# Where the turned queries of a cross-attention loop are evicted, and when their terms are made

### Which function is being tuned?

```python
# x 16x64x512, ctx 16x1601x128, 8 kv heads, 4 query heads for each, head size 16
xq = layernorm(x).reshape(b, s, 8, 4, 16)
xk = ctx.reshape(b, t, 8, 16)
scores = jnp.einsum('bsgrd,btgd->bgrst', xq, xk) / math.sqrt(16)
scores = scores + mask
probs = softmax(scores, axis=-1)
x = x + jnp.einsum('bgrst,btgd->bsgrd', probs, xv).reshape(b, s, 512)   # xv = xk
x = x + latent_attention(layernorm(x))
x = x + ffn(x)
```

### Which lines change?

VectorE evicts the turned queries, behind the second maximum of the even step and ahead of the normalisation of a later task, where ScalarE did it among its exponentials. ScalarE makes one bfloat16 copy of the normalised queries (`q_high`) and writes the terms, both at the end of odd steps behind the exponentials, where one cast stood before them. GpSimd makes the two subtractions of a task behind both moves of an odd step, and each task is normalised four steps before its turn. The statistics of the later tokens are finished by VectorE before the first step, not after its scores. In the first transfers the stores of the split keys go ahead of the mask, the first queries ahead of two of three key parts, and the values behind the keys of the second step. The loops of TensorE, VectorE and ScalarE are cut at the same steps: eight rounds with tasks, six steps unrolled, and the rest without.

```diff
 TASKS = PAIRS * QUARTERS
-TASK_LOOPS = (TASKS - QUARTERS - 1) // 3
...
                 load_tiles(1)
                 load_tiles(2)
+                for q in range(3):
+                    store_first(q)
                 for half in range(2):
                     sp.dma_start(maskrow[half * SEQ:(half + 1) * SEQ, :], mask).then_inc(mask_in, 16)
-                for q in range(3):
-                    store_first(q)
-                for j in range(2):
-                    load_v(sp, j, j, True)
-                for nq in (1, 2, 3):
+                load_rows(0, 1)
+                sp.wait_ge(ev_act, 1)
+                load_queries(sp, 0, 0, 0)
+                for nq in (2, 3):
                     load_rows(0, nq)
-                sp.wait_ge(ev_act, 2)
-                sp.wait_ge(ev_dve, 2)
-                load_queries(sp, 0, 0, 0)
...
+        def task_at(i, ahead=0):
+
+            n = (i + ahead) // 2 + 1
+            return n if (i + ahead) % 2 == 0 and QUARTERS <= n < TASKS else None
...
             def rest(n):
-                pool.wait_ge(q_first, n - QUARTERS + 1)
+                pool.wait_ge(q_highed, n - QUARTERS + 1)
+                wait_count(pool, q_ready, n - QUARTERS)
                 carry_wait(pool, carrier)
-                g.tensor_tensor(rest_h, norm_h, q_terms[:, :, 0, :], ALU.subtract).then_inc(q_rested, 1)
+                g.tensor_tensor(rest_h, norm_h, high_h, ALU.subtract).then_inc(q_rested, 1)
             def last_term(n):
                 pool.wait_ge(q_second, n - QUARTERS + 1)
                 carry_wait(pool, carrier)
                 g.tensor_tensor(q_terms[:, :, 5, :], rest_h, q_terms[:, :, 3, :], ALU.subtract).then_inc(q_ready, 1)
...
-                    if u in tasks and u % 2 == 1:
+                    if u in finished:
                         last_term(QUARTERS * b + (u + 3) // 2)
+                    if u in opened:
+                        rest(QUARTERS * b + (u + 5) // 2)
...
-                if task is not None:
-                    norm_queries(task)
+                if taken is not None:
+                    take_queries(taken)
+                if normed is not None:
+                    norm_queries(normed)
...
             def norm_queries(n):
-                wait_count(dve, q_ready, n - QUARTERS)
+                wait_count(dve, q_rested, n - QUARTERS)
...
-                step(i, i, (i - 5) // 2, task=task_at(i + 2))
-                if i == 0:
-                    finish_stats()
-                    dve.wait_ge(q_stats, 2)
...
+            def take_queries(n):
+                dve.wait_ge(q_turned, n - QUARTERS + 1)
+                v.tensor_copy(q_stackT[:, bass.ds(n, 1)].rearrange("p o b h s -> p h (o b) s"),
+                              q_ps.rearrange("p h (b s) -> p h b s", b=2)).then_inc(q_evac, 1)
...
+            def steps_unrolled(which):
+                for i in which:
+                    step(i, i, (i - 5) // 2, taken=task_at(i), normed=task_at(i, 4))
...
+            finish_stats()
+            dve.wait_ge(q_stats, 2)
+            steps_unrolled(range(FIRST_STEPS))
...
-            def first_terms(n):
+            def high(n):
                 act.wait_ge(q_normed, n - QUARTERS + 1)
-                a.copy(q_terms[:, :, 0:3, :], repeated(norm_h, 3)).then_inc(q_first, 1)
-
-            def second_terms(n):
+                wait_count(act, q_second, n - QUARTERS)
+                a.copy(q_high[:], q_norm[:]).then_inc(q_highed, 1)
+
+            def terms(n):
+                wait_count(act, q_turned, n - QUARTERS)
+                a.copy(q_terms[:, :, 0:3, :], repeated(high_h, 3))
                 act.wait_ge(q_rested, n - QUARTERS + 1)
                 a.copy(q_terms[:, :, 3:5, :], repeated(rest_h, 2)).then_inc(q_second, 1)
...
                     if known(k - 1):
-                        for chunk in range(TAIL):
-                            exp(i - 1, k - 1, chunk)
-                    if task is not None:
-                        take_queries(task)
-                    if known(k - 1):
-                        for chunk in range(TAIL, CHUNKS):
+                        for chunk in range(CHUNKS):
                             exp(i - 1, k - 1, chunk)
                 else:
-                    if task is not None:
-                        first_terms(task)
                     if known(k - 1):
                         for chunk in range(5):
                             exp(i - 1, k - 1, chunk)
-                    if task is not None:
-                        second_terms(task)
+                    if made is not None:
+                        terms(made)
+                    if opened is not None:
+                        high(opened)
                     if known(k - 4):
                         norm(pair, (k - 5) // 2 % 3, reused)
...
+            def steps_unrolled(which):
+                for i in which:
+                    step(i, i, (i - 4 - i % 2) // 2, 16 * ((i - 5) // 6), made=task_at(i, 1), opened=task_at(i, 3))
```

More of the change, by code:

```diff
@@ L61 @@
 TASKS = PAIRS * QUARTERS
-TASK_LOOPS = (TASKS - QUARTERS - 1) // 3
+TASK_LOOPS = 8
+PLAIN_STEPS = FIRST_STEPS + STEP_UNITS * TASK_LOOPS + STEP_UNITS
 def wait_count(eng, sem, value):
@@ L1319, in phase_cross_attention @@
         q_terms = sb("q_terms", [P, 2 * REP, NTERM, HD], BF16)
+        q_high = sb("q_high", [P, P], BF16)
         scores = ps("scores", [P, 4, 512])
@@ L1334, in phase_cross_attention, with shifted_task @@
         q_chain, q_stats, q_turned = sem("q_chain"), sem("q_stats"), sem("q_turned")
[L1335 to L1340, removed]
+        q_normed, q_highed, q_rested, q_second, q_ready = (
+            sem(name) for name in ("q_normed", "q_highed", "q_rested", "q_second", "q_terms_ready"))
+        def task_at(i, ahead=0):
+            n = (i + ahead) // 2 + 1
+            return n if (i + ahead) % 2 == 0 and QUARTERS <= n < TASKS else None
+        def shifted_task(n, m):
+            return None if n is None else STEP_UNITS // 2 * m + n
+        task_loop = range(TASK_LOOPS)
+        plain_loop = range(TASK_LOOPS + 1, (NI - FIRST_STEPS) // STEP_UNITS)
+        between = range(PLAIN_STEPS - STEP_UNITS, PLAIN_STEPS)
+        high_h = q_high[:].rearrange("p (h d) -> p h d", d=HD)
         norm_h = q_norm[:].rearrange("p (h d) -> p h d", d=HD)
@@ L1381, in last_term, with batch @@
                 g.tensor_tensor(q_terms[:, :, 5, :], rest_h, q_terms[:, :, 3, :], ALU.subtract).then_inc(q_ready, 1)
-            def batch(b, x_tile=None, parts=True, more=True, tasks=()):
+            def batch(b, x_tile=None, parts=True, more=True, finished=(), opened=()):
                 for u in range(KV_HEADS):
@@ L1387, in batch @@
                     move(n, 2 * u % 4)
-                    if u in tasks and u % 2 == 1:
-                        rest(QUARTERS * b + (u + 3) // 2)
                     move(n + 1, (2 * u + 1) % 4)
-                    if u in tasks and u % 2 == 1:
+                    if u in finished:
                         last_term(QUARTERS * b + (u + 3) // 2)
+                    if u in opened:
+                        rest(QUARTERS * b + (u + 5) // 2)
                     for part in ((0,), (1, 2), (3,), (4, 5))[u] if parts and u < 4 else ():
@@ L1400, in batch @@
                         add_x(x_tile)
-            every = range(KV_HEADS)
-            batch(0, tasks=every[5:])
-            batch(1, tasks=every)
+            odd = range(1, KV_HEADS, 2)
+            batch(0, finished=odd[2:], opened=odd[1:])
+            batch(1, finished=odd, opened=odd)
             with pool.Fori(1, 3) as bb:
[L1406 to L1409, removed]
+                batch(2 * bb, bb - 1, finished=odd, opened=odd)
+                batch(2 * bb + 1, finished=odd, opened=odd)
+            batch(6, 2, finished=odd, opened=odd)
+            batch(7, finished=odd[:2], opened=odd[:1])
             with pool.Fori(4, PAIRS - 1) as bb:
@@ L1449, in step @@
                     load_x(b // 2 - 1)
-            for j in range(1, SLOTS):
-                load(sp, 0, j, j, True)
+            load(sp, 0, 1, 1, True)
+            for j in range(2):
+                load_v(sp, j, j, True)
+            load(sp, 0, 2, 2, True)
             for i in range(SLOTS, NI):
@@ L1562, in step, with steps_looped @@
                     back(pair)
[L1564 to L1567, removed]
+            def steps_unrolled(which):
+                for i in which:
+                    step(i, i, 64 * (i // SLOTS) + 64, (i - 3) // 2, task=task_at(i))
+            def steps_looped(which, tasks):
+                with pe.Fori(which.start, which.stop) as m:
                     for k in range(FIRST_STEPS, FIRST_STEPS + STEP_UNITS):
-                        task = task_at(k) if loops.start == 0 else None
                         step(STEP_UNITS * m + k, k, 64 * (STEP_UNITS // SLOTS) * m + 64 * (k // SLOTS) + 64,
-                             STEP_UNITS // 2 * m + (k - 3) // 2, task=None if task is None else 3 * m + task)
```

(63 more changed lines are left out.)

### What did one profiled run look like?

The page is one execution under the profiler, slowest core; times in us unless marked ns, Lnnn a source line. Parts: engine busy times, 40 slices in busy tenths (PEclk is TensorE's granted clock), DMA queues, the critical chain, the costliest instruction groups (busy, mean ns, idle before and its releaser), DMA issues. The chain is left out here.

```text
span 1898.6 us, 46891 instructions
## 1 busy us (share of the span) xinstructions
PE 1813.5 (96%) x16732; PEld 1161.4 (61%) x16732; DVE 1279.8 (67%) x2140; ACT 877.6 (46%) x1881; POOL 682.0 (36%) x742
## 2 busy tenths in 40 slices
PE   3999999999999999998999999999999999999998
PEld 2667676667676677676456556556556556544545
DVE  5666666666666666665367777777777775599875
ACT  2677777776666666665333333333333333221111
POOL 2677877777777777754000000000000000000000
PEclk7999999999999999999999999999999999999999
DMA  5334434333444434332311111111111101000000
GB/s 168 102 114 116 117 93 112 110 112 116 123 123 119 120 108 119 115 90 60 149 35 41 33 33 39 37 33 40 34 33 39 37 28 35 1 0 6 11 11 17
DMA packets 110729, 134.26 MB, mean 71 GB/s; under 512 B 47184, under 2 KB 79824, under 8 KB 110672
## 3 DMA queue, kind: packets, MB, share of 16 engines
q1 hardware_dynamic: 104912, 102.82, 19.2%
q0 software_dynamic: 5760, 30.74, 4.7%
HBM read 99.16 MB, written 28.06 MB: 67 GB/s over the span
## 5 line engine op out<-in xcount | busy, mean ns | idle before, releaser
L1591 DVE CUSTOM_DVE_ANT_0 shift<-scores,maskrow 128x1601 f32<-128x1601 f32 x256 | 467.7, 1827 | 319.8 <-PE scores L1474 319.7
L1682 ACT ACTIVATE probsT<-tring 128x512 f32<-128x512 f32 (+1 forms) x896 | 441.2, 570 | 124.5 <-PE tring L1495 114.9
L1365 POOL TENSOR_SCALAR shift<-shift,negmax 128x1601 f32<-128x1601 f32 x256 | 411.4, 1610 | 222.3 <-DVE negmax L1591 219.0
L525 PE MATMUL rope_ps<-xT,wslot 128*128 128x512 f32 x1024 | 466.2, 598 | 1.8 <-DVE out_ps L624 1.8
L1495 PE MATMUL tring<-ident,shift 128*128 128x128 f32 x3072 | 400.5, 279 | 18.4 <-ACT probsT L1682 10.7
L1495 PEld LDWEIGHTS tring<-ident,shift 128*128 128x128 f32 x3072 | 335.1, 142 | 64.2 <-ACT probsT L1682 35.1
L525 PEld LDWEIGHTS rope_ps<-xT,wslot 128*128 128x128 f32 x1024 | 184.4, 190 | 200.6 <-issue 197.9
L506 POOL COPY vpair<-vnat 64x32 f32 (+1 forms) x256 | 53.5, 209 | 671.9 <-PE out_ps L561 624.2
L1474 PE MATMUL scores<-kslot,qslot 96*128 96x512 bf16 (+1 forms) x1024 | 219.5, 337 | 22.2 <-DMA qslot<-q_stackT 11.9
L725 ACT ACTIVATE aprobs<-aprobs 128x512 f32<-128x512 f32 x128 | 80.6, 630 | 229.1 <-DVE aprobs L655 229.1
L645 DVE COPY qb<-rope_ps 64x512 f32<-64x512 f32 x128 | 88.9, 694 | 144.8 <-PE rope_ps L525 142.2
(11 more groups left out here) (177 smaller groups left out, 1969.6 us busy)
## 6 DMA issues: line engine op xcount, KB each, us to landing
kslot<-kparts_scratch SPq DMA_DIRECT2D x128, 150.1 KB
kparts_scratch<-kpart POOLq DMA_DIRECT2D x45, 400.2 KB, 4.7
wslot<-in_wq_rope SPq DMA_DIRECT2D x64, 256.0 KB, 2.6
vslot<-in_ctx_v SPq DMA_DIRECT2D x128, 110.5 KB, 2.1
kslot<-kparts_scratch SPq DMA_DIRECT2D x128, 100.1 KB
kfull<-in_ctx_kT POOLq DMA_DIRECT2D x15, 800.5 KB, 8.3
kslot<-kparts_scratch SPq DMA_DIRECT2D x128, 50.0 KB
qslot<-q_stackT SPq DMA_DIRECT2D x128, 48.0 KB
```

The source lines that it names most:

```text
L525: last = nc.tensor.matmul(rope_ps[half][:], wslot[s][:, ch, :], xT[:, ch, half * 512:(half + 1) * 512], start=(ch == 0), stop=(ch == DC - 1))
L1365: g.tensor_scalar(shift[j][:, 0:CTX_LEN], shift[j][:, 0:CTX_LEN], -1.0, negmax[:, j:j + 1], ALU.mult, ALU.add).then_inc(moved, 1)
L1591: v.tensor_tensor_reduce(out=shift[j][:, 0:CTX_LEN], in0=sc_flat[:, 0:CTX_LEN], in1=maskrow[:], scale=-1.0, scalar=3.0e38, op0=ALU.add, op ...
L1682: a.activation(dst, src, ACT.Exp).then_inc(exped, 1)
```

### How long did it take before?

| what | before |
|---|---|
| time of the 3 runs, median | 1899.94 us |
| the profiled execution's own time | 1900.15 us |
| its span | 1898.6 us |
| TensorE matmul busy | 1813.5 us (96%) |
| VectorE busy | 1279.8 us (67%) |
| ScalarE busy | 877.6 us (46%) |
| GpSimd busy | 682.0 us (36%) |
| TensorE busy, 210.31 to 435.00 us (task steps) | 212.73 of 224.69 us |
| TensorE busy, 435.00 to 860.00 us | 416.23 of 425.00 us |

### What was predicted before the run?

TensorE was taken to bound the loop in the task steps, with VectorE close behind. The terms 8 - 2 + 10 - 5 = 11 us more gave 1911 us, range 1895 to 1923.

### Did it help?

Run time stayed within half a per cent, up by 0.39%.

The changed kernel took 1906.26 us (median of 20 runs, 1903.53 to 1908.79), the kernel before 1899.05 us (20 runs, 1895.59 to 1903.61) beside it. The ratio is 1.0039, with a 95% interval of 1.0032 to 1.0046: slower by 7.2 us. The span of the profiled execution went from 1898.6 to 1904.6 us.

What follows compares the result with a forecast made beforehand.

Steps and rivals of the forecast that it cites:

- The eviction: End of even task steps: behind VectorE's second maximum, it delays the turn back some 0.3 us, 28 times: 8 us lost.
- The casts moved behind the exponentials: Odd steps: the casts no longer stand before the exponentials, 2 us gained.
- The later normalisation: Task steps: 0.69 us later, GpSimd holds it in 14 more steps, about 1.4 us each; half counted, 10 us lost.
- The price of a long hold: One task step of four: normalisation held through two GpSimd moves, costing some 1.5 us each time, 9 us in all.
- The start: Start-up: statistics before the first score, 3 us gained; first queries' transfer ahead of two key transfers, perhaps 2 us more.

### Why was the prediction right or wrong?

The prediction gave 1911 us in a range of 1895 to 1923, against 1906.26 us measured. The direction was right, and so was the wait for the eviction, which is the main cause of the loss. But the prediction called the later normalisation the larger cost, and there it was wrong. That the total came near is in part luck: a cost of 10 us that was mostly absent stood against forecast gains of 7 us, of which 2 to 3 came.

**The eviction: right, a little too large.** The prediction laid VectorE's 0.686 us eviction behind the maximum that ends the step and found the turn back of the outputs, which must wait for it, 0.3 us later in each of 28 task steps, 8 us in all. The trace after shows the eviction at 0.682 us in all 28, TensorE waiting for it 28 times (18.9 us in all), the turn back 0.73 us after the maximum instead of 0.41, and ordinary pairs of steps, timed from one sum of outputs on VectorE to the next, 0.20 to 0.28 us longer; at 0.28 the 28 tasks would make 7.8 us, an upper estimate. This is the main cause: with the eviction alone put back on ScalarE the changed kernel took 1895.34 us, 10.9 us less than with it on VectorE, and with the eviction alone moved to VectorE the kernel before took 1906.38 us, 7.0 us more, with 6.6 us of it in the 28 task pairs. TensorE's weight loads had indeed waited for ScalarE's exponentials, up to 0.62 us at the end of these steps, and most of that is gone (from 70 to 460 us, 27.0 us in 59 waits before and 6.0 us in 21 after); but the work that followed it was then ready before VectorE was, since VectorE cannot start on the eviction until the maximum is done.

**The casts moved behind the exponentials: mis-sized.** Forecast as 2 us gained. With the eviction back on ScalarE and all else as changed, the 27 pairs of steps from the first sum of outputs to the 28th took 369.67 us against 370.38 before, so the casts, the copy of the high part, GpSimd's new order and the earlier normalisation together bring 0.7 us; the casts alone were not measured. In 22 of the 28 steps before, ScalarE's exponentials waited for TensorE behind the cast anyway, mostly for 0.48 us.

**The later normalisation: the step that failed.** The prediction said that the normalisation, starting 0.69 us later, would find GpSimd's second move running in every task step, and that in two of four a cast following without a gap would hold it on, at about 1.4 us each, of which it counted half, 10 us. The first half came true in two of four steps, 14 in all: 1.35 us instead of 0.34. But the hold ended with the move, ahead of the cast, and VectorE had that time to spare: its next maximum still waited 0.28 us for scores. Putting a short reduction in the normalisation's place left the ordinary pairs at 13.68 us, which shows that these holds cost nothing. The 28 task pairs grew by 9.4 us. Less the 6.6 that the eviction alone makes, 2.8 us are left, and less the estimate of 7.8 only 1.6. They lie where GpSimd held the normalisation for over 3 us, one hold more and slightly longer ones. The two effects are not separate: with the eviction back on ScalarE the 27 pairs lost 9.7 us, 2.2 more than 27 x 0.28, since in four of the seven long cases the normalisation then also got in ahead of GpSimd's DMA issue.

**The price of a long hold: mis-sized too.** The forecast took 1.5 us for each; in the kernel after, the pair with a long hold is 1.8 us longer than an ordinary one. Without any hold a batch row's four pairs fell by 1.0 us only, from 56.5 to 55.5. TensorE still waits 0.56 us there for GpSimd's move, which stands late behind its key splits and a DMA issue, as it waited in the changed kernel beside the hold.

On this the Trainium skill, page "SBUF — State Buffer", section "Who interferes with whom", says that a one-source VectorE operation in a two-port mode and a GpSimd operation exclude each other for whole instructions, while a reduction never contends. The trace agrees in kind: the normalisations from SBUF were held (0.34 to 3.56 us), the 28 reductions put in their place were not (0.271 to 0.283 us), nor the evictions from PSUM (0.682 us each). It differs in length: the hold reached over two GpSimd instructions in seven cases. It differs in order too: the page gives the ports to whoever issues first, but in four of the seven VectorE's record starts 0.28 to 0.29 us before the first of the two moves, and it was held all the same (3.55 to 3.56 us).

**The start: mis-sized.** Forecast as 5 us, 3 for the statistics and 2 for the transfers. The first score started 1.17 us earlier and the first sum of outputs 2.39 us earlier, and the start alone, put into the kernel before, took 1.6 us off (1899.36 to 1897.73). VectorE's maximum behind the statistics did start 3.5 us sooner, but the one after it then waited 3.20 us for TensorE, which was turning the first scores at half clock: a gap in one engine's row is worth only what the next engine had left to spare.

The two traces add up to 9.4 - 2.4 - 0.8 = 6.2 us: the 28 task pairs, the earlier first sum of outputs, and what the later steps without tasks made good. The spans differ by 6.0 us and the timed medians by 7.2.

### What carries over to other kernels?

For an eviction that another engine's next instruction waits for, ask first which engine can end it sooner, and not which does it faster. Here 1.01 us on ScalarE, in the middle of its work, ended 0.3 us before VectorE's maximum did, and 0.68 us on VectorE, behind that maximum, ended 0.7 us after it. Lay the moved instruction into the timeline at its new place, and look at when its waiter could have started. An instruction that another engine holds costs only what lies beyond the next thing its own engine waits for, and a second late engine can stand behind the first, so the length of a hold is not what its removal brings. It missed both ways here: the long holds brought 1.0 us a batch row instead of 1.8, and the eviction put back brought 9.7 us in 27 pairs instead of 7.6, as it let other holds go.

### What did the hardware show that was not expected?

A VectorE instruction held by GpSimd is not always let in at the next end of a GpSimd instruction. Requested while one move ran alone, the normalisation ended with it (1.35 us). Requested 1.06 us after the first of two moves had started, it was let in between them (0.62 us). In the seven long cases it waited for both moves, although in three of them it came up to 0.16 us after the first had started (63.20 against 63.04 us) and in four before it, during the DMA issue. What decides between the two is open. Whether the maximum that releases the second move ended ahead of the first move does not: at 63.20 us it ended after the first had started, and the normalisation was held through both. Nor does the time of the request alone. In the kernel before, two normalisations came 0.22 us before the first of two moves; one took 0.35 us (at 175.42 us) and the other 3.50 us (at 340.14 us). With the eviction alone moved to VectorE, two came 0.38 to 0.39 us after the first move had started; one was let in between the moves (1.31 us at 176.43 us) and the other held through both (2.89 us at 231.34 us).

The granted clock of TensorE between 20 and 40 us differed between executions: 0.50 or 0.51 in the profiled runs of the kernels before and after and of the kernel before with only the start changed, 1.00 in the three other experiments, with the eviction put back, with it alone moved and with the normalisation left out. So what the start is worth is read here from the first three alone.
